# Second cross-attention: normalised rows in PSUM, mask products on row groups, scaling by ScalarE

## The chip, the cores and the metric

The kernel runs on one core of a Trainium2 chip. The metric is the device time of one execution in microseconds (us). Five engines with queues of their own take part: TensorE (PE, with PEld for its weight loads), VectorE (DVE), ScalarE (ACT), GpSimd (POOL) and SyncE (SP), which issues most transfers. They are ordered by semaphores that the program sets by hand.

## What is computed

Two blocks run on `x` of 4 x 1024 x 256. The first is a one-head cross-attention and a recurrent feed-forward part, the second a 16-head cross-attention and a quantised feed-forward part. The change lies in the second attention:

```python
x = x + _L1_xattn_ref(_layernorm(x), ctx_1024, ctx_1024, mask, Wq, Wk, Wv, Wo)

    q, k, v = split_heads(query @ Wq), split_heads(key @ Wk), split_heads(value @ Wv)
    scores = jnp.einsum('bhqd,bhkd->bhqk', q, k) / jnp.sqrt(64)
    scores = scores + mask                      # mask: (4, 1, 1, 77)
    attn = jax.nn.softmax(scores, axis=-1)
    ctx = jnp.einsum('bhqk,bhkd->bhqd', attn, v)
    hidden = ctx.transpose(0, 2, 1, 3).reshape(...) @ Wo
```

There are 77 keys, so a row of `x` has 16 x 77 = 1232 scores.

## The kernel before

The 4096 rows are 32 tiles of 128 rows (`NT = 32`). Query and key weights are folded beforehand into `G1`, value and output weights into `VW1`, each as a float16 pair of a high and a low part. A product of two such pairs takes three passes: high x high, high x low, low x high. The scores are cut into three head groups `HG` of 5, 5 and 6 heads, that is 385, 385 and 462 columns, one PSUM bank each; tiles take banks 0 to 2 and 3 to 5 in turn. `ADDMASK_STEPS` of DVE, made during the first block, split the scaled mask into three bfloat16 parts on rows 0 to 2 of `mask3`; the other 125 rows are zero.

The program is a list of steps `s`, and each engine has its own `step3(s)`, written out by hand; within an engine the order in the code is the order of execution. The work of one tile lies in several steps:

- ACT at step s - 2: `xn3`, the normalised rows in float32 (L995), then their float16 high part `x16` (L1000). DVE at step s - 1 makes the low part, `low_of_x` (L1351), with `xn3` and `x16` as inputs. SP transposes both into `xT3` (L587).
- PE at step s: `scores(q)` for the three groups, each 6 passes and then one product of `ones3` with `mask3` over all 128 rows. It waits for `xT3_ready` first.
- DVE at step s: `largest(q)` (L1372), `shift(q)` (L1382), `sums(q)` (L1390) and `reciprocals` (L1398) of the 16 sums. ACT at step s: `exps_by_head` (L952, then L958 for the 5 heads of group 0), `exps(1)` and `exps(2)` (L967).
- Step s + 1: POOL multiplies the reciprocals by a constant, `rec3s` (L737), waits for its own result, scales the probabilities (L720), makes the layer-norm factors (L749, L753, L756) and then the low parts `low(e)` (L729). ACT makes the high parts `high(e)` (L978). SP transposes high and low parts into `aT` (L596, L601).
- PE at step s + 2: 30 products of 256 columns with `VW1`, 20 after the high transpose has landed and 10 after the low one, into bank 6 or 7 in turn. DVE at step s + 3 adds the result to `x` (L1427), behind `largest(0)` and `low_of_x`, and then takes the statistics of the next norm (L1199).

In steps 3, 5 and 7 DVE also runs `row_scales`, and in steps 4, 6 and 8 ACT runs `integer_weights`, for the last feed-forward part.

L1616 is the helper `mm`, the line of every matmul below. The order of two semaphores matters for what follows: `rec3_ready` (reciprocals made, DVE) releases L737, and `x_after_attn3` (result added, DVE) releases the bank that the 30 products write.

Of the kernel before, what the change touches and what calls it, by code (L numbers as in the profile page):

```python
# [32 lines left out]
def two_block_kernel(nc, x, ctx_in, keep_mask, add_mask, Wq0, bq0, Wk0, bk0, Wv0, bv0, Wo0, bo0,  # L33
# [30 lines left out]
    BY_POOL, BY_VECTOR = (1, 2, 4, 5), (0, 3)  # L64
    WARM = 16
# [12 lines left out]
    with ExitStack() as ctx:  # L78
# [103 lines left out]
        mscale = col("mscale")  # L182
        nm3, nm4 = col("nm3"), col("nm4")
# [113 lines left out]
        xn3 = wk(D)  # L297
# [132 lines left out]
        ADDMASK_STEPS = 9  # L430
        full = NI - 1
# [93 lines left out]
        def _(sp):  # L525
# [8 lines left out]
            def load_x(t0_, t1_, s):  # L534
# [20 lines left out]
            load_small(am3[0:3, :], add_mask.rearrange("b x y k -> (b x y k)").rearrange("(a n) -> a n", a=1)  # L555
                       .to_broadcast([3, B * L]), s)
# [103 lines left out]
        def _(pool):  # L660
# [53 lines left out]
            def step3(s):  # L714
# [94 lines left out]
        def _(act):  # L809
# [136 lines left out]
            def step3(s):  # L946
# [32 lines left out]

                if is_tile(s):  # L980
                    exps_by_head()
# [84 lines left out]
        def _(dve):  # L1066
# [92 lines left out]
            def mask_step(k):  # L1159
# [3 lines left out]
                am, pieces, parts = am3[0:3, :], [p_[0:3, :] for p_ in am3p], [b_[0:3, :] for b_ in am3b]  # L1163
                if k == 0:
# [3 lines left out]
                    ins = v.tensor_scalar(am, am, LOWEST, mscale[0:3, :], ALU.max, ALU.mult)  # L1168
# [10 lines left out]
                elif k == 6:  # L1179
                    ins = v.tensor_scalar(am3r[0:3, :], parts[0], ident[0:3, 0:1], None, ALU.mult)  # L1180
                elif k == 7:
                    ins = v.scalar_tensor_tensor(pieces[2], parts[1], ident[0:3, 1:2], am3r[0:3, :], ALU.mult, ALU.add)
                else:
                    ins = v.scalar_tensor_tensor(mask3[0:3, :, :].rearrange("p b k -> p (b k)"), parts[2], ident[0:3, 2:3],
# [168 lines left out]
            def step3(s):  # L1353
# [61 lines left out]
                if s == NT:  # L1415
# [4 lines left out]
                    last_part(0, False)  # L1420
                if is_tile(s):
# [192 lines left out]
        def _(pe):  # L1614
# [162 lines left out]
            def step3(s):  # L1777
                n, i = n3, s - 2

                def scores(q):  # L1780
                    h0, nh = HG[q]
# [4 lines left out]
                    o_ = banks[3 * (s % 2) + q][:, 0:nh * L]  # L1786
                    for l, r in ((0, 0), (0, 1), (1, 0)):
                        for c in range(NC):
                            mm(o_, xT3[s % 2][:, l * NC + c, :], G1[r][:, batch(s), c, h0 * L:(h0 + nh) * L],
                               c == 0 and l + r == 0, False)  # L1790
                    mm(o_.rearrange("p (h k) -> p h k", h=nh), ones3[:, :],
                       mask3[:, batch(s):batch(s) + 1, :].to_broadcast([P, nh, L]), False, True)\
                        .then_inc(n["scores3_done"], 1)

                if is_tile(s):
                    pe.wait_ge(*landed("xT3_ready", s))
                    if s == 0:
                        pe.wait_ge(n1["relu_ready"], NT)
# [4 lines left out]
                    if s == 0:  # L1803
                        pe.wait_ge(n1["y2_ready"], NT)
                    scores(2)
                if i == NT - 1:
                    wait(pe, n["x_after_attn3"], i - 1)
                    o_ = banks[6 + i % 2][:, 0:D]
# [11 lines left out]
                elif is_tile(i):  # L1820
                    wait(pe, n["x_after_attn3"], i - 1)
# [3 lines left out]
                    o_ = banks[6 + i % 2][:, 0:D]  # L1825
# [110 lines left out]
```

## Time and profile before

| what | value |
|---|---|
| time, median of three runs | 557.0 us (556.02 to 558.12) |
| profiled execution | 556.58 us |
| its span, first to last instruction | 554.8 us |
| PE busy | 498.0 us, 90% of the span |
| DVE busy | 475.3 us, 86% |
| ACT busy | 383.6 us, 69% |
| POOL busy | 358.3 us, 65% |

The busy shares are means over stages of different kinds. The second attention fills the stretch from about 209 to 456 us; there the shares of all four engines are well above these means. The time of the profiled execution is 1.8 us above its span.

### The profile page before, as it was taken

To read this page: it belongs to the slowest core of one execution; us is meant where nothing else is said; L and a number is where in the kernel's file an instruction comes from. 1 tells how busy PE (TensorE), PEld (TensorE's weight loads), DVE (VectorE), ACT (ScalarE), POOL (GpSimd) and SP (SyncE) were. 2 spreads that over 40 slices of the span, in tenths; PEclk is the share of its full clock that TensorE was granted. 3 is DMA by queue.
4 is the path that set the end of the run, shared out by engine and by line. 5 is a ranking of instruction groups with operands and counts; after the bars stand their busy time and mean duration, and the time that the engine had idled before them with its cause. 6 is when DMAs were issued, how large, how long until landed. Compare 5 with 4: busy or idle time off the path is not lost.

```text
span 554.8 us, 11176 instructions
## 1 busy us (share of the span) xinstructions
PE 498.0 (90%) x3192; PEld 352.1 (63%) x3192; DVE 475.3 (86%) x1363; ACT 383.6 (69%) x1027; POOL 358.3 (65%) x490
## 2 busy tenths in 40 slices
PE   7988999999999977997998999999999956999395
PEld 5765777777787753665665666776767742333283
DVE  3888888999999968899998988998988855999695
ACT  2354455555656647699897888888988824999590
POOL 1024445555555554798888898998998942999230
PEclk9999999999999998999999999999999996999699
DMA  7940202022031255656688676566765541332398
GB/s 260 368 147 2 29 11 40 2 38 40 17 63 38 40 167 96 115 106 119 148 170 131 101 115 110 100 118 102 119 115 112 105 96 41 92 89 45 113 341 276
DMA packets 153157, 60.14 MB, mean 108 GB/s; under 512 B 136008, under 2 KB 148873, under 8 KB 153097
## 3 DMA queue, kind: packets, MB, share of 16 engines
q1 hardware_dynamic: 149189, 50.34, 43.2%
q0 software_dynamic: 3600, 8.91, 4.8%
q8 instruction: 26, 0.43, 0.3%
q14 instruction: 34, 0.28, 0.2%
q10 hardware_dynamic: 308, 0.18, 0.1%
HBM read 12.88 MB, written 4.19 MB: 31 GB/s over the span
## 4 chain that ended last, share of the span: by engine, by line
DVE 17%; POOL 11%; PE 10%; DMA 9%; ACT 5%; issue 5%; SPq 1%; DVEq 0%; POOLq 0%; ACTq 0%
PE bank L1616 10%; DMA work<-work 9%; POOL work L729 5%; DVE small L1532 3%; DVE small L1372 3%; POOL work L720 2%; ACT work L1062 2%; DVE arena L1527 2%; DVE work L1382 2%; POOL small L749 2%; DVE work L1351 1%; DVE small L1199 1%; ACT xn L934 1%; DVE x_sb L1427 1%; DVE work L1508 1%
## 5 line engine op out<-in xcount | busy, mean ns | idle before, releaser
L1616 PE MATMUL bank<-arena,work 128*128 128x256 f16 (+2 forms) x1536 | 225.3, 299 | 19.3 <-DMA work<-work 19.1
L1616 PEld LDWEIGHTS bank<-arena,work 128*128 128x128 f16 x1536 | 149.5, 98 | 81.0 <-DMA work<-work 17.0
L1616 PE MATMUL bank<-work 128*128 128x128 f32 (+3 forms) x704 | 124.6, 324 | 2.0 <-POOL work L688 2.0
L1616 PEld LDWEIGHTS bank<-work 128*128 128x128 f32 (+1 forms) x704 | 99.2, 192 | 10.3 <-POOL work L688 3.4
L729 POOL TENSOR_TENSOR work<-work 128x770 f16<-128x770 f32 (+1 forms) x62 | 82.9, 1358 | 0.4 <-ACT work L978 0.4
L720 POOL TENSOR_TENSOR work<-work,small 128x770 f32<-128x770 f32 (+1 forms) x63 | 79.9, 1288 | 2.8 <-DVE small L1418 0.2
L1372 DVE TENSOR_REDUCE small<-bank 128x5 f32<-128x385 f32 (+1 forms) x96 | 55.0, 573 | 11.7 <-PE bank L1616 11.4
L958 ACT ACTIVATE work<-bank,small 128x77 f32<-128x77 f32 x160 | 64.3, 415 | 1.1
L1199 DVE BATCH_NORM_STATS2 small<-x_sb 128x6 f32<-128x256 f32 x128 | 51.1, 416 | 1.7 <-DVE x_sb L1427 0.5
L967 ACT ACTIVATE work<-work,small 128x385 f32<-128x385 f32 x64 | 41.7, 651 | 9.3 <-DVE work L1382 9.0
L978 ACT ACTIVATE work<-work 128x770 f16<-128x770 f32 (+1 forms) x64 | 46.0, 719 | 2.1 <-DVE work L1412 1.4
L712 POOL TENSOR_TENSOR x_sb<-x_sb,sdrow 128x256 f32<-128x256 f32 x32 | 23.3, 728 | 32.7 <-DVE sdrow L1259 32.7
L1382 DVE TENSOR_TENSOR work<-bank,small 128x385 f32<-128x385 f32 x64 | 38.4, 600 | 6.4
L696 POOL TENSOR_TENSOR small<-small 128x2 f32<-128x2 f32 (+1 forms) x34 | 23.2, 682 | 28.7 <-DVE small L1303 25.8
L749 POOL TENSOR_TENSOR small<-small 128x2 f32<-128x2 f32 (+1 forms) x37 | 25.3, 684 | 24.6 <-DVE small L1449 20.8
L1390 DVE TENSOR_REDUCE small<-work 128x5 f32<-128x385 f32 x64 | 37.7, 589 | 1.6 <-ACT work L967 1.6
L1239 DVE SCALAR_TENSOR_TENSOR work<-work,small 128x128 f32<-128x128 f32 x128 | 36.6, 345 | 2.0 <-POOL work L682 1.4
L1616 PE MATMUL bank<-mask,ones 128*128 128x385 bf16 (+1 forms) x96 | 33.1, 345 | 0.0
L1616 PE MATMUL bank<-work,wuT 128*128 128x512 bf16 x96 | 30.0, 396 | 2.6 <-DVE arena L1527 2.6
L958 ACT ACTIVATION_READ_ACCUMULATOR work<-bank,small 128x1 f32 x160 | 32.2, 202 | 0.0
L1532 DVE TENSOR_REDUCE small<-arena 128x1 f32<-128x512 f32 x48 | 30.2, 677 | 2.1 <-POOL arena L790 1.8
L1616 PE MATMUL bank<-wdT,work 128*128 128x256 bf16 x192 | 24.6, 291 | 7.7 <-DMA work<-work 5.5
(181 smaller groups left out, 924.6 us busy)
## 6 DMA issues: line engine op xcount, KB each, us to landing
work<-work POOLq DMA_DIRECT2D x15, 384.0 KB, 4.1
out_x<-x_sb SPq DMA_DIRECT2D x7, 512.0 KB, 4.2
x_sb<-in_x SPq DMA_DIRECT2D x3, 1024.0 KB, 13.1
work<-work POOLq DMA_DIRECT2D x7, 256.0 KB, 2.3
work<-work SPq DMA_TRANSPOSE x105, 3.4
xn<-xn POOLq DMA_DIRECT2D x3, 384.0 KB, 2.8
arena<-in_L_xattn_Wk SPq DMA_DIRECT2D x1, 1024.0 KB, 9.8
arena<-in_L_xattn_Wq SPq DMA_DIRECT2D x1, 1024.0 KB, 12.2
```

The lines of the kernel that those rows point to most:

```text
L720: nc.gpsimd.tensor_tensor(part, part, rec3s[:, h0:h0 + nh].unsqueeze(2).to_broadcast([P, nh, L]), ALU.mult).then_inc(n["probs3_ready"], 1)
L729: nc.gpsimd.tensor_tensor(P16[i % 2][:, 1, cols_], es[i % 2][:, cols_], P16[i % 2][:, 0, cols_], ALU.subtract).then_inc(n["P16_ready"], 1)
L958: last = nc.scalar.activation(es[s % 2][:, h * L:(h + 1) * L], banks[3 * (s % 2)][:, h * L:(h + 1) * L], ACT.Exp, scale=unscale[:, 0:1], b ...
L967: nc.scalar.activation(part, part, ACT.Exp, scale=unscale[:, 0:1]).then_inc(n["exp3_done"], 1)
L978: nc.scalar.activation(P16[i % 2][:, 0, cols_], es[i % 2][:, cols_], ACT.Copy).then_inc(n["P16_high"], 1)
L1199: v.bn_stats(st, tile(i)).then_inc(n[tag + "_stats"], 1)
L1239: last = v.scalar_tensor_tensor(dst[:, c, :], dx[:, c, :], mu[:, c:c + 1], xT2[:, c, 0:P], ALU.mult, ALU.add)
L1372: v.tensor_reduce(mx3[:, h0:h0 + nh] if q else nmx, banks[3 * (s % 2) + q][:, 0:nh * L] .rearrange("p (h k) -> p h k", h=nh), AX.X, ALU.ma ...
L1382: v.tensor_tensor(es[s % 2][:, h0 * L:(h0 + nh) * L].rearrange("p (h k) -> p h k", h=nh), banks[3 * (s % 2) + q][:, 0:nh * L].rearrange("p ...
L1390: v.tensor_reduce(sum3[:, h0:h0 + nh], es[s % 2][:, h0 * L:(h0 + nh) * L] .rearrange("p (h k) -> p h k", h=nh), AX.X, ALU.add).then_inc(n[ ...
L1532: v.tensor_reduce(hmxv[:, g, m:m + 1], hT[:, m, bass.ds(g * GW, GW)], AX.X, ALU.max, apply_absolute_value=True).then_inc(n["hmax_ready"], 1)
L1616: return nc.tensor.matmul(o_, l, r, start=start, stop=stop)
```

## The change

`xn3` moves from SBUF to bank 7 of PSUM, and the 30 products of every tile go to bank 6 (`attn3`) instead of to 6 and 7 in turn, so that PE waits for `x_after_attn3` of the tile before (value `i`) and not of the one before that (`i - 1`). DVE's addition of the result goes to the head of its step, ahead of `largest(0)` and `low_of_x`. The mask lies on three sets of 32 rows (0 to 31, 32 to 63, 64 to 95), each of which holds the three parts; the product of group q reads set q alone, and all three are issued first in the step, ahead of the wait for `xT3_ready`. ACT makes `rec3s` at the head of its step, with the wait for `rec3_ready`; POOL keeps only the wait for `rec3_scaled`. Preparation: the mask is loaded to 96 rows instead of 3, and one reduction of 128x96 to 128x3 makes `pick`.

```diff
-        xn3 = wk(D)
+        xn3, attn3 = banks[7][:, 0:D], banks[6][:, 0:D]
...
                 elif is_tile(i):
-                    pool.wait_ge(n["rec3_ready"], i + 1)
-                    nc.gpsimd.tensor_scalar(rec3s, rec3, PROB_SCALE, None, ALU.mult).then_inc(n["rec3_scaled"], 1)
                     pool.wait_ge(n["rec3_scaled"], i + 1)
                     scale_probs(0)
...
+                if is_tile(i) and i < NT - 1:
+                    act.wait_ge(n["rec3_ready"], i + 1)
+                    wait(act, n["probs3_ready"], 2 * i)
+                    nc.scalar.activation(rec3s, rec3, ACT.Copy, scale=PROB_SCALE).then_inc(n["rec3_scaled"], 1)
                 if is_tile(s):
                     exps_by_head()
...
+                    v.tensor_reduce(pick, ident[:, 0:MASK_ROWS].rearrange("p (g r) -> p r g", g=len(HG))[:, 0:3, :], AX.X, ALU.add)
...
+                if is_tile(j):
+                    dve.wait_ge(n["attn3_out"], j + 1)
+                    v.scalar_tensor_tensor(tile(j), attn3, unscale[:, 1:2], tile(j), ALU.mult, ALU.add)\
+                        .then_inc(n["x_after_attn3"], 1)
                 if is_tile(s):
                     largest(0)
                 if is_tile(s + 1) and s != 0:
                     low_of_x(s + 1)
-                if is_tile(j):
-                    dve.wait_ge(n["attn3_out"], j + 1)
-                    v.scalar_tensor_tensor(tile(j), banks[6 + j % 2][:, 0:D], unscale[:, 1:2], tile(j), ALU.mult, ALU.add)\
-                        .then_inc(n["x_after_attn3"], 1)
...
+                    rows = slice(q * MR, (q + 1) * MR)
+                    mm(score_bank(q).rearrange("p (h k) -> p h k", h=nh), ones3[rows, :],
+                       mask3[rows, batch(s):batch(s) + 1, :].to_broadcast([MR, nh, L]), True, False)
...
+                elif is_tile(s):
                     if s == 1:
                         pe.wait_ge(n1["fold_low"], 2 * folds(U_LAST))
-                    scores(0)
-                    scores(1)
-                    if s == 0:
-                        pe.wait_ge(n1["y2_ready"], NT)
-                    scores(2)
+                    for q in range(len(HG)):
+                        mask(q)
+                    pe.wait_ge(*landed("xT3_ready", s))
+                    for q in range(len(HG)):
+                        scores(q)
...
-                    wait(pe, n["x_after_attn3"], i - 1)
+                    wait(pe, n["x_after_attn3"], i)
```

Three places show how the instructions move. On PE, one step of a tile in the middle of the attention; 128x385 and 128x462 are the column counts of the groups, `mask,ones` the mask products. Before:

```order
L1616 MATMUL bank<-arena,work 128x385 [waits exp3_heads,xT3_ready_0]
L1616 MATMUL bank<-arena,work 128x385 x5
L1616 MATMUL bank<-mask,ones 128x385
L1616 MATMUL bank<-arena,work 128x385 [waits scores3_shifted]
L1616 MATMUL bank<-arena,work 128x385 x5
L1616 MATMUL bank<-mask,ones 128x385
L1616 MATMUL bank<-arena,work 128x462 [waits scores3_shifted]
L1616 MATMUL bank<-arena,work 128x462 x5
L1616 MATMUL bank<-mask,ones 128x462
L1616 MATMUL bank<-arena,work 128x256 [waits aT_high_0,x_after_attn3]
L1616 MATMUL bank<-arena,work 128x256 x19
```

The same step of PE with the change (L1623 is the helper `mm` there):

```order
L1623 MATMUL bank<-mask,ones 128x385 [waits exp3_heads]
L1623 MATMUL bank<-mask,ones 128x385 [waits scores3_shifted]
L1623 MATMUL bank<-mask,ones 128x462 [waits scores3_shifted]
L1623 MATMUL bank<-arena,work 128x385 [waits xT3_ready_0]
L1623 MATMUL bank<-arena,work 128x385 x11
L1623 MATMUL bank<-arena,work 128x462 x6
L1623 MATMUL bank<-arena,work 128x256 [waits aT_high_0,x_after_attn3]
L1623 MATMUL bank<-arena,work 128x256 x19
```

The three mask products now stand together ahead of the wait for the transposed rows, where each stood behind the passes of its group. On DVE, the end of one step and the head of the next, before:

```order
L1398 RECIPROCAL small<-small 128x16 [waits rec3_scaled,exp3_heads,sum3_ready]
L1372 TENSOR_REDUCE small<-bank 128x5 [waits max3_scaled,scores3_done]
L1351 TENSOR_TENSOR work<-work 128x256 [waits x16_high]
L1427 SCALAR_TENSOR_TENSOR x_sb<-bank,small,x_sb 128x256 [waits attn3_out]
L1199 BN_STATS small<-x_sb 128x6
```

The same place of DVE with the change:

```order
L1405 RECIPROCAL small<-small 128x16 [waits rec3_scaled,exp3_heads,sum3_ready]
L1430 SCALAR_TENSOR_TENSOR x_sb<-bank,small,x_sb 128x256 [waits attn3_out]
L1379 TENSOR_REDUCE small<-bank 128x5 [waits max3_scaled,scores3_done]
L1358 TENSOR_TENSOR work<-bank,work 128x256 [waits x16_high]
L1206 BN_STATS small<-x_sb 128x6
```

The addition has gone ahead of `largest(0)`, and `low_of_x` has one input in a bank. On ACT, the end of one step and the head of the next, before:

```order
L995 ACTIVATE work<-x_sb,small 128x256 [waits x16_ready,ln3_shift]
L1000 ACTIVATE work<-work 128x256 [waits xT3_ready_0,xn3_ready]
L1006 ACTIVATE xn<-x_sb,small 128x256 [waits ln4_shift]
L952 ACTIVATE small<-small 128x5 [waits exp3_heads,max3_ready]
L958 ACTIVATE work,small<-bank,small 128x77 [waits P16_ready,rec3_ready,max3_scaled]
```

The same place of ACT with the change:

```order
L1000 ACTIVATE bank<-x_sb,small 128x256 [waits x16_ready,ln3_shift]
L1005 ACTIVATE work<-bank 128x256 [waits xT3_ready_0,xn3_ready]
L1011 ACTIVATE xn<-x_sb,small 128x256 [waits ln4_shift]
L984 ACTIVATE small<-small 128x16 [waits probs3_ready,rec3_ready]
L953 ACTIVATE small<-small 128x5 [waits exp3_heads,max3_ready]
```

One short activation, L984, stands between the norm of the next part and the exponentials, and `xn3` is written to and read from a bank.

## Rows read from the trace of the kernel before

**Rows 1.** Stage table, 309 to 444.2 us: busy time and instructions per engine, granted clock.

```profile
309.00:444.20 135.20, 132.84 (x969) 94.27 (x969) 120.38 (x319) 117.85 (x342) 125.76 (x152) 1.00 0.64 111
```

**Rows 2.** Timeline of PE, one step: start us, duration us, instruction.

```profile
360.32 0.33 PE L1616 MATMUL bank<-mask,ones 128*128 128x385 bf16 x1
360.49 1.15 PE L1616 MATMUL bank<-arena,work 128*128 128x385 f16 x6
...
362.80 0.36 PE L1616 MATMUL bank<-mask,ones 128*128 128x462 bf16 x1
363.00 4.42 PE L1616 MATMUL bank<-arena,work 128*128 128x256 f16 x36
367.26 0.33 PE L1616 MATMUL bank<-mask,ones 128*128 128x385 bf16 x1
```

**Rows 3.** Timeline of POOL, the same step.

```profile
360.90 0.26 POOL L737 TENSOR_SCALAR small<-small 128x16 f32<-128x16 f32 x1
361.25 2.58 POOL L720 TENSOR_TENSOR work<-work,small 128x770 f32<-128x770 f32 x2
...
365.06 2.67 POOL L729 TENSOR_TENSOR work<-work 128x770 f16<-128x770 f32 x2
367.83 0.26 POOL L737 TENSOR_SCALAR small<-small 128x16 f32<-128x16 f32 x1
```

**Rows 4.** Timelines of DVE and of ACT, the same step, idle time before in brackets.

```profile
360.06 0.25 DVE L1398 RECIPROCAL small<-small 128x16 f32<-128x16 f32 x1
360.69 0.56 DVE L1372 TENSOR_REDUCE small<-bank 128x5 f32<-128x385 f32 x1 [0.37 <-PE bank L1616]
...
361.49 0.48 DVE L1427 SCALAR_TENSOR_TENSOR x_sb<-bank,small,x_sb 128x256 f32<-128x256 f32 x1
...
360.21 0.59 ACT L1006 ACTIVATE xn<-x_sb,small 128x256 f32<-128x256 f32 x1
361.28 0.30 ACT L952 ACTIVATE small<-small 128x5 f32<-128x5 f32 x1 [0.48 <-DVE small L1372]
```

**Rows 5.** Timelines of PE in narrow windows, one fold: products of 64 rows.

```profile
194.78 0.81 PE L1616 MATMUL bank<-work 128*128 128x256 f32 x3
195.00 0.59 PE L1616 MATMUL bank<-work 128*128 128x256 f32 x2
195.52 0.53 PE L1616 MATMUL bank<-arena 64*128 64x308 f32 x2
195.89 0.43 PE L1616 MATMUL bank<-arena 64*128 64x308 f32 x2
196.24 0.48 PE L1616 MATMUL bank<-work 128*128 128x256 f32 x1
```

**Rows 6.** Groups by line and shape: count, then busy us and mean ns.

```profile
L1616 PEld LDWEIGHTS bank<-mask,ones 128*128 128x128 bf16 x96 | 9.5, 99 | 7.5 <-issue 0.3
...
L1616 PEld LDWEIGHTS bank<-arena 64*128 64x128 f32 x64 | 4.8, 184 | 7.1 <-issue 5.0 <-DVE arena L1221 2.1
```

**Rows 7.** DVE by line: duration in ns as min/median/max, start of first and last.

```profile
L1259 DVE SCALAR_TENSOR_TENSOR sdrow<-work,bank x32: 400/421/423, 43.5 to 209.4; 128x256 f32<-128x256 f32 x32
L1351 DVE TENSOR_TENSOR work<-work x32: 406/417/1637, 204.0 to 432.0; 128x256 f16<-128x256 f32 x32
```

**Rows 8.** Waits of PE, 208 to 446 us: total us, times, longest us.

```profile
PE bank L1616 <- DMA work<-work: 14.6, 14, 3.8
```

**Rows 9.** Timeline of PE, three of five such waits, first and last included.

```profile
285.28 1.15 PE L1616 MATMUL bank<-arena,work 128*128 128x385 f16 x6 [0.61 <-DMA work<-work]
...
293.05 2.25 PE L1616 MATMUL bank<-arena,work 128*128 128x256 f16 x16 [1.72 <-DMA work<-work]
...
344.36 2.25 PE L1616 MATMUL bank<-arena,work 128*128 128x256 f16 x16 [0.76 <-DMA work<-work]
```

**Rows 10.** Chain that ended last, ahead of these waits: start us, length us.

```profile
280.04 1.50 DVE work L1351
```

**Rows 11.** Timeline of PE at the end of the attention.

```profile
452.91 2.79 PE L1616 MATMUL bank<-arena,work 128*128 128x256 f16 x24 [1.82 <-DMA work<-work]
```

More of the change, by code:

```diff
@@ L1162, in mask_step @@
                 wait(dve, a_, k)
-                am, pieces, parts = am3[0:3, :], [p_[0:3, :] for p_ in am3p], [b_[0:3, :] for b_ in am3b]
+                rows = slice(0, MASK_ROWS)
+                am, pieces, parts = am3[rows, :], [p_[rows, :] for p_ in am3p], [b_[rows, :] for b_ in am3b]
                 if k == 0:
@@ L1167, in mask_step @@
                     dve.wait_ge(n0["small_loaded"], 48)
[L1168 removed]
+                    v.tensor_reduce(pick, ident[:, 0:MASK_ROWS].rearrange("p (g r) -> p r g", g=len(HG))[:, 0:3, :], AX.X, ALU.add)
+                    ins = v.tensor_scalar(am, am, LOWEST, mscale[rows, :], ALU.max, ALU.mult)
                 elif k == 1:
@@ L1179, in mask_step @@
                 elif k == 6:
-                    ins = v.tensor_scalar(am3r[0:3, :], parts[0], ident[0:3, 0:1], None, ALU.mult)
+                    ins = v.tensor_scalar(am3r[rows, :], parts[0], pick[rows, 0:1], None, ALU.mult)
                 elif k == 7:
-                    ins = v.scalar_tensor_tensor(pieces[2], parts[1], ident[0:3, 1:2], am3r[0:3, :], ALU.mult, ALU.add)
+                    ins = v.scalar_tensor_tensor(pieces[2], parts[1], pick[rows, 1:2], am3r[rows, :], ALU.mult, ALU.add)
                 else:
-                    ins = v.scalar_tensor_tensor(mask3[0:3, :, :].rearrange("p b k -> p (b k)"), parts[2], ident[0:3, 2:3],
+                    ins = v.scalar_tensor_tensor(mask3[rows, :, :].rearrange("p b k -> p (b k)"), parts[2], pick[rows, 2:3],
                                                  pieces[2], ALU.mult, ALU.add)
@@ L1778, in step3, with score_bank, mask @@
                 n, i = n3, s - 2
-                def scores(q):
-                    h0, nh = HG[q]
+                def score_bank(q):
+                    return banks[3 * (s % 2) + q][:, 0:HG[q][1] * L]
+                def mask(q):
+                    nh = HG[q][1]
                     if q == 0:
@@ L1788, in scores @@
                         for c in range(NC):
[L1789 to L1795, printed above, removed]
-                    pe.wait_ge(*landed("xT3_ready", s))
-                    if s == 0:
-                        pe.wait_ge(n1["relu_ready"], NT)
+                            last = mm(score_bank(q), xT3[s % 2][:, l * NC + c, :], G1[r][:, batch(s), c, h0 * L:(h0 + nh) * L],
+                                      False, l == 1 and c == NC - 1)
@@ L1799, in step3 @@
+                    last.then_inc(n["scores3_done"], 1)
+                if s == 0:
+                    pe.wait_ge(n1["relu_ready"], NT)
+                    mask(0)
+                    mask(1)
+                    pe.wait_ge(*landed("xT3_ready", s))
+                    scores(0)
+                    scores(1)
+                    pe.wait_ge(n1["y2_ready"], NT)
+                    mask(2)
+                    scores(2)
+                elif is_tile(s):
                     if s == 1:
                         pe.wait_ge(n1["fold_low"], 2 * folds(U_LAST))
-                    scores(0)
@@ L1820, in step3 @@
                 elif is_tile(i):
-                    wait(pe, n["x_after_attn3"], i - 1)
+                    wait(pe, n["x_after_attn3"], i)
                     if i == 0:
```

15 lines of the change are left out of this document (9 added, 6 removed).

## The prediction

> **What bounds the kernel now.** I read the stage table first, then one step of the second attention in the timelines of PE, POOL, DVE and ACT, then the waits and the chain of waits around the slow steps. In the long even stretch of the attention PE is busy 132.84 of 135.20 us at a granted clock of 1.00, the upper of its two levels, and POOL 125.76, while DVE and ACT reach 120.38 and 117.85 [rows 1]. So the pace there is PE's. One step of the timeline says the same: from one mask product to the mask product of the next tile it is 367.26 - 360.32 = 6.94 us, and no row between has idle time before it [rows 2]. POOL's step is as long, 367.83 - 360.90 = 6.93, with gaps of about 0.1 only [rows 3]: PE cannot become faster for long unless POOL does too. DVE idles 0.37 before `largest(0)`, waiting for PE, and ACT 0.48 before it can start the exponentials [rows 4].
>
> Not all steps are that even. After its first wait of 3.8 us PE waits 14.6 - 3.8 = 10.8 us more for transposes, 13 times [rows 8].
>
> **The mask products.** In a step the three mask products take the engine for 0.17 us twice and 0.20 once (the spacing of the starts: 360.32 to 360.49, 362.80 to 363.00), 0.53 in all [rows 2]. What they take as three products of 32 rows side by side, the trace shows only for products of 64 rows, in the folds. There the two halves start together (x2 at 195.52, x2 at 195.89), so row groups do overlap [rows 5]. The crossing has a price. Three products of 256 columns last 0.81 together and the last two of them 0.59, so they are spaced 0.22, one alone lasts 0.37, and the last starts at 195.22; the 64-row pair could start at 195.44 and starts at 195.52, 0.08 late. The first pair lasts 0.53 and the second 0.43: 0.10 for weights that were not loaded ahead. On the way out a pair of 308 columns needs 0.22 x 308 / 256 = 0.26; the next product starts 0.35 behind it, 0.09 late, and lasts 0.48 in place of 0.37, 0.11 again. That is 0.17 of gaps and 0.21 of weights. The weights there are float32 and load in 184 ns; those of the mask load in 99 [rows 6]. I take a quarter of the weights' part, 0.05, because a load half as long has half as much to show and part of that fits into the gap. The block then costs 0.20 (the longest of the three) + 0.17 + 0.05 = 0.42 and saves 0.11 a tile. The ends are far apart: 0.20 without any crossing (saves 0.33), 0.58 with the full price of the folds (costs 0.05), and 0.53 + 0.22 = 0.75 if groups of 32 rows run one after another (costs 0.22). I stay near the folds, since these are the only products on row groups in the trace. Thirty tiles give **-3.3 us**.
>
> The page "TensorEngine Tiling (Array Packing)" of the Trainium skill, section Tiling Modes, says that a change of the tiling mode drains TensorE. The trace agrees, with 0.08 on the way in and 0.09 on the way out. By that rule alone, with nothing of the weights hidden behind the drain, the term is not -3.3 but thirty times 0.05, +1.5, and the time is that of the first rival below.
>
> The products also stand ahead of the wait for the transposed rows now. Their own waits (exponentials and shifts of the tile two before) are long over, and only the same step's passes queue behind them. Where the rows are late, the block disappears in the wait. I count that against the next part, not twice.
>
> **`low_of_x` with one input in PSUM.** L1351 takes 0.417 us in the median and up to 1.637 [rows 7]. The profile shows the long ones as busy, not as waiting; both inputs are in SBUF, and POOL's L720 starts at the same place of the step [rows 3, 4]. L1259, as wide, with one input in a bank and one in SBUF, runs among POOL's work of the first block 32 times and never takes more than 0.423 [rows 7]. So I take 0.42 for the new instruction and no long ones; the ends are 0.40 and, if a bank does not protect it, today's 1.64. What a long one is worth shows in the chain of waits: it has 1.50 us of L1351 at 280.04 [rows 10], then the statistics behind it, POOL's norm factors and POOL's low parts. PE then waits 0.61 at 285.28 for rows and 1.72 at 293.05 for low parts. There are five such waits with a long L1351 ahead of them, the last of 0.76 at 344.36, and they make 3.7 of the 10.8 us [rows 9]. The instruction of 1.50 is 1.08 longer than the median, and POOL gains a further 0.35 (below), so the 1.72 falls to about 0.3 and the others go, less some slow landings that remain: **-3.0 us**, between 0 and -3.7.
>
> **Reciprocals scaled by ACT.** POOL loses L737, 0.26, the gap before it (365.06 + 2.67 = 367.73 to 367.83, 0.10) and most of the gap behind it (361.16 to 361.25, 0.09): 6.93 becomes about 6.5 [rows 3]. On its own this gives nothing, since PE sets 6.94; it is what lets POOL follow. ACT gets one short activation, nearest to L952 with 0.30 [rows 4]. It lies in ACT's 0.48 of idle time, between L1006, which ends at 360.80, and L952. L720 can start at about 361.1 + 0.1, where it starts at 361.25 today. The wait for the reciprocals, over at 360.31, is added on ACT; behind it queue the exponentials, and they wait for the later `largest(0)` of DVE anyway. Without that cover it would cost 0.30 a tile, 9 us. Price: 0.
>
> **One bank for the result, and the addition first.** DVE's 0.48 of L1427 moves into its idle 0.37; PE's scores of group 0 end later too, by 0.42 - 0.17 = 0.25, as all three mask products now precede them, so the idle time holds it [rows 4]. PE needs the addition only at its products of 256 columns, which start at 363.00 [rows 2]; DVE would make it at about 360.3 to 360.8, 2.2 us of cover. At the very end the last tile's first products wait for the addition of the tile before, but PE idles 1.82 us behind them for the next transfer [rows 11]. In steps 3, 5 and 7 DVE carries the row scales and has no idle time, so 0.48 goes in front of the exponentials: at most 1.4 us, of which I take **+0.8**. The exponentials start 0.25 later against PE's scores in every step; no row in the even stretch shows PE waiting for the high parts, so this is 0 unless the transposes land late.
>
> **Preparation.** One more reduction on DVE, nearest to L1398's 0.25 [rows 4], once in the first block: 0, at most +0.3. The load of the mask grows to 96 rows and is first read in step 4 of the first block, by DVE: 0.
>
> **Sum.** -3.3 - 3.0 + 0.8 = -5.5 us against the profiled 556.58 us (span 554.8 and 1.8 around it), so 551.1. The median shown is 0.4 above the profiled execution, and against it I say **551.5**.
>
> **Rivals** (all against the median).
> *The crossing eats the saving.* PE drains and shows its weights at both ends at the full price of the folds: 0.58 a block, 1.5 - 3.0 + 0.8 = -0.7, 556.3. For it: the folds pay this every time. The page of the Trainium skill on tiling, named above, leads here too. Against it: their weights take twice the time to load.
> *The other side: groups of 32 rows do not overlap.* The three products follow one another, 0.75 to 0.91 a block, 0.22 to 0.38 more a tile: 6.6 to 11.4 - 3.0 + 0.8 = +4.4 to +9.2, 561.4 to 566.2. For it: three groups of 32 occur nowhere in the trace. Against it: halves of 64 start together. It decides from a block of 0.53 + 2.2 / 30 = 0.60 on; there the gain is gone.
> *The crossing is free.* With a block near 0.20 the step falls until the next engine holds it: ACT has 6.94 - 0.48 + 0.30 = 6.76 at most and DVE 6.94 - 0.37 = 6.57, so about 6.65. Thirty times -0.29 is -8.7, with the rest -10.9: 546.
> *The long L1351 stay*, because they come from something else than its inputs: -3.3 + 0.8, 554.5.
>
> **How the numbers follow.** My forecast has 0.48, the crossing that eats the saving 0.20, the long L1351 that stay 0.08, the serial groups 0.15, the free crossing 0.09. The forecast's own range is 549 to 554.5: the stall term may be 3 us smaller, and a block 0.08 cheaper gives 2.5 more. The range from 547 to 561 leaves out the serial case and the free one, about 0.2 with what the others put outside. A difference of 0.5%, 2.8 us, is about what a measurement of this kernel can tell from no change. Faster (under 554.2): 0.42 of the forecast, 0.09 of the free crossing and 0.05 of the next two, 0.56. Slower (over 559.8): the serial groups and 0.01 of the first rival, 0.16. The rest, 0.28, is the same.
>
> **What would show it.** In the timeline of PE three mask products that start within 0.02 us of each other and a step of about 6.83; three starts 0.17 apart would show the serial case, a gap of over 0.3 before the first passes the first rival. `low_of_x` should never take more than 0.45. PE's waits for transposes should fall from 14.6 to about 11.6. POOL should show idle time before L720, released by ACT. The forecast fails if ACT, with the added activation, becomes the one whom DVE and POOL wait for, or if the later high parts make PE wait for their transposes.

## The result and the profile after

The changed kernel takes 553.37 us in the median of 13 runs (551.97 to 554.74), the kernel before 555.87 beside it (13 runs, 554.19 to 558.12): ratio 0.9953, interval 0.9936 to 0.9971, so 2.6 us were gained where 5.5 were forecast. In a second comparison (below) the same kernel gave 0.9931, 3.8 us. The profiled execution took 552.02 us, its span is 550.2.

One step of PE, then the same step in a narrower window (columns: start us, duration us, instruction):

```profile
355.12 0.37 PE L1623 MATMUL bank<-mask,ones 32*128 32x385 bf16 x3
355.42 6.58 PE L1623 MATMUL bank<-arena,work 128*128 128x385 f16 x48
361.94 0.37 PE L1623 MATMUL bank<-mask,ones 32*128 32x385 bf16 x3
...
358.57 0.49 PE L1623 MATMUL bank<-arena,work 128*128 128x256 f16 x3
```

The three mask products make one row of 0.37 us, so they do run side by side, and the passes start 0.30 behind them. The step is 361.94 - 355.12 = 6.82, where it was 6.94 [rows 2]. Without mask products it would be 6.94 - 0.53 = 6.41, so the block costs 0.41, its way in and out included.

POOL, DVE and ACT in the same step:

```profile
353.63 2.67 POOL L732 TENSOR_TENSOR work<-work 128x770 f16<-128x770 f32 x2 [0.16 <-ACT work L979]
356.63 2.39 POOL L723 TENSOR_TENSOR work<-work,small 128x770 f32<-128x770 f32 x2 [0.34 <-ACT small L984]
...
355.80 0.25 DVE L1405 RECIPROCAL small<-small 128x16 f32<-128x16 f32 x1
355.97 0.39 DVE L1430 SCALAR_TENSOR_TENSOR x_sb<-bank,small,x_sb 128x256 f32<-128x256 f32 x1
356.61 0.56 DVE L1379 TENSOR_REDUCE small<-bank 128x5 f32<-128x385 f32 x1 [0.26 <-PE bank L1623]
357.09 0.41 DVE L1358 TENSOR_TENSOR work<-bank,work 128x256 f16<-128x256 f32 x1
...
356.36 0.20 ACT L984 ACTIVATE small<-small 128x16 f32<-128x16 f32 x1
357.21 0.30 ACT L953 ACTIVATE small<-small 128x5 f32<-128x5 f32 x1 [0.65 <-DVE small L1379]
```

POOL has idle time now and waits for ACT's reciprocals. DVE makes the addition (L1430) and still waits 0.26 for the passes of group 0; ACT has its new activation (L984) and still 0.65 to spare before the exponentials [rows 3, 4 before].

`low_of_x` (its duration as min/median/max in ns) has no long instruction any more, where it reached 1637 [rows 7]:

```profile
L1358 DVE TENSOR_TENSOR work<-bank,work x32: 408/414/425, 204.7 to 426.2; 128x256 f16<-128x256 f32 x32
```

PE's waits between 208 and 446 us (total, times, longest), and a selection of them from the timeline:

```profile
PE bank L1623 <- DMA work<-work: 14.6, 13, 3.3
...
PE bank L1623 <- DVE x_sb L1430: 0.8, 1, 0.8
```

```profile
248.00 3.45 PE L1623 MATMUL bank<-arena,work 128*128 128x256 f16 x30 [0.78 <-DVE x_sb L1430]
...
365.85 3.44 PE L1623 MATMUL bank<-arena,work 128*128 128x256 f16 x30 [0.30 <-DMA work<-work]
...
430.90 1.26 PE L1623 MATMUL bank<-arena,work 128*128 128x256 f16 x10 [0.86 <-DMA work<-work]
442.07 3.43 PE L1623 MATMUL bank<-arena,work 128*128 128x256 f16 x30 [3.08 <-DMA work<-work]
446.09 2.68 PE L1623 MATMUL bank<-arena,work 128*128 128x256 f16 x23 [0.58 <-DVE x_sb L1430]
450.42 0.94 PE L1623 MATMUL bank<-arena,work 128*128 128x256 f16 x7 [1.65 <-DMA work<-work]
```

The 14.6 is the same figure as before [rows 8], and a trap. The attention ends earlier, and the wait of 3.08 at 442.07, for the last tile's transposes, now lies inside the window; before, its counterpart stands at 446.99, outside. Without it 11.5 us are left, 3.1 less (0.5 of that lies in the first wait, 3.3 for 3.8). What is new is the wait of 0.78 for the addition and waits like that of 0.30 at 365.85, ahead of the first 30 products of a tile: for high parts, which stop PE in one of 19 steps of the even stretch before and in two after, 0.53 us together. The other two waits of that stretch are for low parts, 0.86 at 430.90 and this one:

```profile
326.63 1.27 PE L1623 MATMUL bank<-arena,work 128*128 128x256 f16 x10 [0.75 <-DMA work<-work]
```

So step, block and stalls all came out as forecast in the trace, whose execution is 556.58 - 552.02 = 4.6 us shorter. But the kernel before was profiled in one of its longer executions (0.7 above its median), the changed one 1.35 below its median. The medians are what counts, and they miss 3 us. In the traces the attention, from its first product to its last, takes 246.9 us before and 242.4 in both traces of the changed kernel. Of the kernel before there is one trace only, so how typical its waits are, and how much of the missing 3 us lies there, stays open.

### The profile page after: what moved, and what is told of

The parts are those of the page before. It is cut to its first block and busy times, and to the rows that moved or that the text cites. A ratio compares the mean times of both kernels' runs of the same rounds, so it can differ in the third digit from the quotient of the medians.

```text
span 550.2 us, 11176 instructions
## 1 busy us (share of the span) xinstructions
PE 494.8 (90%) x3192; PEld 343.9 (62%) x3192; DVE 466.5 (85%) x1364; ACT 379.9 (69%) x1058; POOL 346.1 (63%) x459
## 5 line engine op out<-in xcount | busy, mean ns | idle before, releaser
L1623 PE MATMUL bank<-arena,work 128*128 128x256 f16 (+2 forms) x1536 | 216.5, 299 | 17.7 <-DMA work<-work 16.2
L1623 PEld LDWEIGHTS bank<-arena,work 128*128 128x128 f16 x1536 | 147.3, 98 | 84.5 <-issue 14.5
L1623 PE MATMUL bank<-work 128*128 128x128 f32 (+3 forms) x704 | 124.2, 324 | 2.0 <-POOL work L691 2.0
L1623 PEld LDWEIGHTS bank<-work 128*128 128x128 f32 (+1 forms) x704 | 99.0, 191 | 10.1 <-POOL work L691 3.4
L723 POOL TENSOR_TENSOR work<-work,small 128x770 f32<-128x770 f32 (+1 forms) x63 | 76.2, 1230 | 17.8 <-ACT small L984 17.4
L732 POOL TENSOR_TENSOR work<-work 128x770 f16<-128x770 f32 (+1 forms) x62 | 82.8, 1357 | 6.3 <-ACT work L979 6.1
L979 ACT ACTIVATE work<-work 128x770 f16<-128x770 f32 (+1 forms) x64 | 46.0, 719 | 2.2 <-DVE work L1419 1.4
L1623 PE MATMUL bank<-work,wuT 128*128 128x512 bf16 x96 | 29.5, 390 | 2.6 <-DVE arena L1534 2.6
L1623 PE MATMUL bank<-wdT,work 128*128 128x256 bf16 x192 | 24.9, 293 | 7.6 <-DMA work<-work 5.5
L1623 PE MATMUL bank<-work,wgT 128*128 128x512 bf16 x96 | 29.8, 393 | 1.2 <-DMA work<-work 0.7
```

The lines of the kernel that those rows point to most:

```text
L723: nc.gpsimd.tensor_tensor(part, part, rec3s[:, h0:h0 + nh].unsqueeze(2).to_broadcast([P, nh, L]), ALU.mult).then_inc(n["probs3_ready"], 1)
L732: nc.gpsimd.tensor_tensor(P16[i % 2][:, 1, cols_], es[i % 2][:, cols_], P16[i % 2][:, 0, cols_], ALU.subtract).then_inc(n["P16_ready"], 1)
L979: nc.scalar.activation(P16[i % 2][:, 0, cols_], es[i % 2][:, cols_], ACT.Copy).then_inc(n["P16_high"], 1)
L1623: return nc.tensor.matmul(o_, l, r, start=start, stop=stop)
```

## The experiments

Three theories stood against each other. **A**: POOL's step has to become shorter together with PE's. **B**: PE alone sets the pace. **C**, formed after the first four runs: the place of the mask products costs something. ACT makes the high parts of a tile only behind the exponentials of group 0 of the next tile, and these wait for that group's passes. So the high parts must be made and transposed between the end of PE's passes for group 0 and PE's first product of the result one step later. The low parts are on the same chain, as POOL's L732 waits for ACT's high parts (L979, in the rows above). Of the old mask products two stood inside this distance; in the change all three stand ahead of group 0, outside it.

**Mask products alone.** The kernel before with sets of 32 rows, ahead of the passes, as in the change; the rest of the diff left out. Against the changed kernel:

```diff
-        xn3, attn3 = banks[7][:, 0:D], banks[6][:, 0:D]
+        xn3 = wk(D)
...
+                    nc.gpsimd.tensor_scalar(rec3s, rec3, PROB_SCALE, None, ALU.mult).then_inc(n["rec3_scaled"], 1)
...
-                    wait(pe, n["x_after_attn3"], i)
-                    o_ = attn3
+                    wait(pe, n["x_after_attn3"], i - 1)
+                    o_ = banks[6 + i % 2][:, 0:D]
```

> The kernel before with the mask products alone changed: three sets of 32 rows, ahead of the passes; the normalised x stays in SBUF, POOL scales the reciprocals, the result alternates between two banks and the addition stays behind the first maximum. Theory A (PE's block and POOL's step go together): the block costs 0.30 instead of 0.53 of PE's engine, 0.12 less in the step of 6.94, but POOL's step of 6.93 with its scaling of the reciprocals stays, so at most 0.02 a step is gained, 0.3 to 0.6 us in all: ratio to before 0.999, 555.3 us where before is 555.9, and the step stays at 6.93. Theory B (PE alone set the pace): thirty times 0.12, -3.6 us, ratio 0.9935.

Measured: 557.41 against 555.72 us, ratio 1.0033 (1.0012 to 1.0053), slower. Both expectations missed. PE waits in the even stretch (300 to 436 us, the window of all the rows on waits below) for

```profile
PE bank L1621 <- DMA work<-work: 5.6, 6, 1.2
```

against 3.0 in 6 waits of the kernel before in that window. With `low_of_x` left in SBUF, the new mask products only bring more waiting, and not through more long `low_of_x`: four of the 32 take over 0.6 us here, eight in the kernel before.

**Everything but the mask products.**

```diff
-                    for q in range(len(HG)):
-                        mask(q)
...
+                    mm(o_.rearrange("p (h k) -> p h k", h=nh), ones3[:, :],
+                       mask3[:, batch(s):batch(s) + 1, :].to_broadcast([P, nh, L]), False, True)\
+                        .then_inc(n["scores3_done"], 1)
```

> The changed kernel with the mask products as they were (three full products behind the passes), everything else as changed. If low_of_x with an operand in PSUM takes away waits of PE for transposes worth 3.0 us, as forecast, and the addition first costs 0.8: before - 2.2, ratio 0.996. If those waits were slow landings of transposes that stay (theory A): before + 0 to 0.8, ratio 1.000 to 1.0015. The step is 6.94 in both.

Measured: 551.39, ratio 0.9915 (0.9895 to 0.9934). Both expectations missed. It is faster than the whole change by the first comparison (0.9953), 2.1 us; against the second (0.9931) the intervals overlap. PE's new mask products gain nothing as they stand. Stage row of this kernel (length, busy time and instructions of PE, PEld, DVE, ACT, POOL, then the granted clock), and behind it the changed kernel's row of the same stretch:

```profile
309.00:440.00 131.00, 130.63 (x960) 93.31 (x957) 116.02 (x315) 114.43 (x356) 117.28 (x131) 1.00 0.63 113
```

```profile
309.00:440.00 131.00, 127.77 (x953) 87.63 (x950) 115.56 (x313) 113.72 (x355) 116.33 (x131) 1.00 0.63 112
```

With the old products PE is busy 130.63 of 131 us and waits for no transpose; with the new ones it is busy 127.77. Of its 3.2 us of idle time 1.0 is the start of the last tile's wait, from 438.99 on; the rest is waiting in the even stretch. Timelines of PE and SP in this kernel, and of SP in the changed one:

```profile
352.63 4.42 PE L1623 MATMUL bank<-arena,work 128*128 128x256 f16 x36
...
348.13 1.35 SPq L599 DMA_TRANSPOSE work<-work  x1
```

```profile
354.55 1.33 SPq L599 DMA_TRANSPOSE work<-work  x1
```

From the issue of the high parts to PE's first product of the result there are 352.63 - 348.13 = 4.50 us here, and in the changed kernel 358.57 - 354.55 = 4.02.

**The normalised x in SBUF again.**

```diff
-        xn3, attn3 = banks[7][:, 0:D], banks[6][:, 0:D]
+        xn3, attn3 = wk(D), banks[6][:, 0:D]
```

> The changed kernel with the normalised x in SBUF again; the result stays in one bank and the addition first. The forecast's term: low_of_x shows long instructions again, up to 1.6, and PE's waits rise by 3, so the changed kernel + 3.0, ratio to before 1.001. Rival: POOL no longer scales the reciprocals, and is idle elsewhere when low_of_x runs, or has the slack to swallow the long ones: the changed kernel + 0 to 0.7, ratio 0.9955 to 0.9965.

Measured: 564.33, ratio 1.0161 (1.0126 to 1.0195), 11.5 us above the changed kernel. Both expectations were far too low. `low_of_x` in this kernel by line, and one instance in the timelines of DVE and POOL:

```profile
L1358 DVE TENSOR_TENSOR work<-work x32: 406/422/1729, 205.4 to 436.7; 128x256 f16<-128x256 f32 x32
```

```profile
349.15 1.73 DVE L1358 TENSOR_TENSOR work<-work 128x256 f16<-128x256 f32 x1
...
349.12 2.58 POOL L723 TENSOR_TENSOR work<-work,small 128x770 f32<-128x770 f32 x2 [0.58 <-ACT small L984]
```

POOL begins L723 at 349.12, DVE begins `low_of_x` at 349.15 and takes 1.73 instead of 0.41. The change's other edits move the two to the same place of the step. So the long instructions are a collision of DVE with POOL, and with an operand in PSUM they are gone. The page "SBUF — State Buffer" of the Trainium skill, section Who interferes with whom, has the rule: a DVE instruction with two SBUF inputs contends with a GpSimd instruction that reads SBUF, and the order of issue decides who blocks. These rows agree: POOL began 0.03 us ahead, and DVE's instruction is the long one. Over 0.6 us are 15 of the 32 here, 8 in the kernel before and none in the changed one.

**POOL scales the reciprocals again.**

```diff
+                    pool.wait_ge(n["rec3_ready"], i + 1)
+                    nc.gpsimd.tensor_scalar(rec3s, rec3, PROB_SCALE, None, ALU.mult).then_inc(n["rec3_scaled"], 1)
...
-                    nc.scalar.activation(rec3s, rec3, ACT.Copy, scale=PROB_SCALE).then_inc(n["rec3_scaled"], 1)
```

> The changed kernel with POOL scaling the reciprocals again (0.26 and the gap of 0.1 on POOL, one activation of 0.20 less on ACT). Theory A: POOL's step is 6.9 again and PE's 6.82 can't be kept; thirty times 0.08 to 0.11: the changed kernel + 2.4 to 3.3, ratio to before 1.000, with PE waiting for low parts in most steps. Rival (ACT's activation is what delays POOL and the low parts): no slower than the changed kernel, ratio 0.9945.

Measured: 552.38, ratio 0.9934 (0.9908 to 0.996): no slower than the changed kernel. Theory A falls. POOL's timeline in this kernel:

```profile
343.23 0.26 POOL L740 TENSOR_SCALAR small<-small 128x16 f32<-128x16 f32 x1
343.57 2.40 POOL L723 TENSOR_TENSOR work<-work,small 128x770 f32<-128x770 f32 x2
...
350.05 0.26 POOL L740 TENSOR_SCALAR small<-small 128x16 f32<-128x16 f32 x1
```

POOL keeps up at 350.05 - 343.23 = 6.82 with L740 in its step. L723 takes 2.40 where it took 2.58 [rows 3] against an SBUF `low_of_x`: POOL's step of 6.93 was no floor, part of it was the same collision.

**Masks of the next tile ahead of the products of the result.** This puts the short block inside the distance.

```diff
                 elif is_tile(i):
+                    if is_tile(s + 1):
+                        for q in range(len(HG)):
+                            mask(q, s + 1)
                     wait(pe, n["x_after_attn3"], i)
```

> The changed kernel with the three mask products of the next tile between the passes of this tile and the products of the result, in place of ahead of the next passes. Theory C (distance): what the high parts must fit in is PE's time from the end of group 0's passes to the first product of the result one step later; it is 6.82 + 3.15 - 1.20 = 8.77 us in the changed kernel, 6.94 + 3.66 - 1.32 = 9.28 with full products behind the passes, and 9.07 here, at the same step of 6.82. The high parts' margin before PE grows from about 0.45 to 0.75, the waits of the even stretch (2.1 us) mostly go: the changed kernel - 2 to -4, ratio to before 0.988 to 0.992. Rival (what the row groups cost lies in the groups themselves, or late transposes stop PE wherever the block stands): as the changed kernel, 0.995.

Measured: 549.05 against 555.37, ratio 0.9891 (0.9871 to 0.9912), 3.4 us faster than the changed kernel by its first comparison and 2.2 by its second, as theory C said. Timelines of PE and SP in this kernel, and its waits, the changed kernel's behind them:

```profile
344.20 0.37 PE L1623 MATMUL bank<-mask,ones 32*128 32x385 bf16 x3
344.51 6.58 PE L1623 MATMUL bank<-arena,work 128*128 128x256 f16 x48
351.03 0.37 PE L1623 MATMUL bank<-mask,ones 32*128 32x385 bf16 x3
...
340.10 1.34 SPq L599 DMA_TRANSPOSE work<-work  x1
```

```profile
PE bank L1623 <- DMA work<-work: 1.1, 4, 0.3
```

```profile
PE bank L1623 <- DMA work<-work: 2.1, 4, 0.9
```

The step is 351.03 - 344.20 = 6.83, as short as in the changed kernel, and from issue to first product there are 344.51 - 340.10 = 4.41 us. The waits of the stretch are 1.1 instead of 2.1 (1.7 in the second trace of the changed kernel); the rest of the gain stands in no row on waits.

**Full products, ahead of the passes.** The new place without row groups.

```diff
-                    mm(score_bank(q).rearrange("p (h k) -> p h k", h=nh), ones3[rows, :],
-                       mask3[rows, batch(s):batch(s) + 1, :].to_broadcast([MR, nh, L]), True, False)
+                    mm(score_bank(q).rearrange("p (h k) -> p h k", h=nh), ones3[:, :],
+                       mask3[:, batch(s):batch(s) + 1, :].to_broadcast([P, nh, L]), True, False)
```

> The changed kernel with full mask products of 128 rows, but ahead of the passes as in the change. Theory C: step 6.94, distance 6.94 + 3.15 - 1.20 = 8.89 instead of 9.28, so waits for high parts come back as in the changed kernel and the shorter block is lost: the changed kernel + 2 to 3.6, ratio to before 0.999 to 1.002. Rival (the row groups, not their place, cost the time): as with full products behind the passes, 0.9915.

Measured: 553.12, ratio 0.9968 (0.9953 to 0.9983). The rival (0.9915) is out: only the place differs from the run without the new masks, and it costs 0.0053, 2.9 us. PE's waits for transposes in the even stretch are 0.9 us here and none there, in an execution that lies 1.6 below this kernel's median; the rest of the 2.9 was not traced to a wait. The cost is less than theory C had expected, and the row groups in this place are worth only 0.8 to 2.1 us (0.9953 and 0.9931 against 0.9968, the intervals overlap or touch).

**The PSUM operand alone.** The kernel before with `xn3` in bank 7 and so the result in bank 6; masks, POOL's scaling and the addition at their old places. Against the kernel before:

```diff
-        xn3 = wk(D)
+        xn3, attn3 = banks[7][:, 0:D], banks[6][:, 0:D]
...
-                    wait(pe, n["x_after_attn3"], i - 1)
-                    o_ = banks[6 + i % 2][:, 0:D]
+                    wait(pe, n["x_after_attn3"], i)
+                    o_ = attn3
```

> The kernel before with the normalised x in a PSUM bank, and so the result in one bank; mask products, POOL's scaling and the place of the addition as before. The nine long low_of_x, together 6.75 us over the median, go. Forecast's term: 3.0 us less waiting, ratio to before 0.9945. Rival (the stall was one of several reasons in the same steps, POOL's step of 6.93 leaves nothing to recover with): 0 to -1, ratio 0.998 to 1.000. A second rival, from the run with x in SBUF: the whole gain of the run without the row groups is this, 0.9915.

Measured: 551.98, ratio 0.9941 (0.9919 to 0.9963): 3.3 us, the forecast's -3.0. Its waits for transposes in the even stretch are 0.7 instead of 3.0:

```profile
PE bank L1621 <- DMA work<-work: 0.7, 2, 0.4
```

**The addition late again.**

```diff
-                if is_tile(j):
-                    dve.wait_ge(n["attn3_out"], j + 1)
-                    v.scalar_tensor_tensor(tile(j), attn3, unscale[:, 1:2], tile(j), ALU.mult, ALU.add)\
-                        .then_inc(n["x_after_attn3"], 1)
                 if is_tile(s):
                     largest(0)
                 if is_tile(s + 1) and s != 0:
                     low_of_x(s + 1)
+                if is_tile(j):
+                    dve.wait_ge(n["attn3_out"], j + 1)
+                    v.scalar_tensor_tensor(tile(j), attn3, unscale[:, 1:2], tile(j), ALU.mult, ALU.add)\
+                        .then_inc(n["x_after_attn3"], 1)
```

> The changed kernel with the addition behind largest(0) and low_of_x again. In the even stretch DVE waits 0.26 for the passes of group 0 behind the addition, so the exponentials can't start earlier: no difference there. In the steps with row scales they start 0.4 earlier: 0 to -1.2 us, ratio to before 0.9935 to 0.9955. Rival (the addition sits on the chain of the high parts in every step): the changed kernel - 2 or more, 0.991 or less, with the waits for high parts gone.

Measured: 553.54, ratio 0.9967 (0.994 to 0.9995), not to be told from the changed kernel; the expected 0.9935 to 0.9955 lies lower, its upper part within the interval. The rival is out: in the even stretch the addition is not on the chain. There DVE waits for PE in front of `largest(0)` just the same, here without the addition ahead of it:

```profile
354.33 0.56 DVE L1379 TENSOR_REDUCE small<-bank 128x5 f32<-128x385 f32 x1 [0.29 <-PE bank L1623]
```

Ahead of the even stretch it is another matter. PE waits for the late addition twice, in an execution 3.0 us above this kernel's median:

```profile
249.65 5.12 PE L1623 MATMUL bank<-arena,work 128*128 128x256 f16 x30 [1.94 <-DVE x_sb L1434]
...
267.42 5.12 PE L1623 MATMUL bank<-arena,work 128*128 128x256 f16 x30 [2.29 <-DVE x_sb L1434]
```

Behind each wait the granted clock leaves the upper of its two levels for a time: it is 0.66 from 249.70 to 254.70 and 0.67 from 267.40 to 272.50, with 1.00, the upper level, from 254.80 to 266.00. So the 30 products take 5.12 us where the changed kernel, behind its wait of 0.78 at 248.00, takes 3.45. The two waits and the lower clock make 7.6 us here. The median shows no such difference.

**Masks ahead of the result's products, POOL scaling.** The edits of the two runs together, here the second:

```diff
+                    nc.gpsimd.tensor_scalar(rec3s, rec3, PROB_SCALE, None, ALU.mult).then_inc(n["rec3_scaled"], 1)
...
-                    nc.scalar.activation(rec3s, rec3, ACT.Copy, scale=PROB_SCALE).then_inc(n["rec3_scaled"], 1)
```

> The masks of the next tile ahead of the result's products, and POOL scales the reciprocals again. Theory C: the distance is that of the run with the masks there, 9.07 us, and POOL is idle some 0.4 us a step, so 0.26 more on POOL fits into 6.82: as that run, ratio to before 0.988 to 0.991. Rival (POOL at 6.9 holds the step): thirty times 0.1, 0.9945.

Measured: 549.11 against 555.61, ratio 0.9881 (0.9852 to 0.9909). Who scales makes no difference here either. This and the run with ACT scaling are the fastest versions found, 6 to 6.6 us under the kernel before and 2.2 to 4.0 under the change as it stands.

**Full products ahead of the result's products.** Against the run with the short block there:

```diff
-                    mm(banks[3 * (s % 2) + q][:, 0:nh * L].rearrange("p (h k) -> p h k", h=nh), ones3[rows, :],
-                       mask3[rows, batch(s):batch(s) + 1, :].to_broadcast([MR, nh, L]), True, False)
+                    mm(banks[3 * (s % 2) + q][:, 0:nh * L].rearrange("p (h k) -> p h k", h=nh), ones3[:, :],
+                       mask3[:, batch(s):batch(s) + 1, :].to_broadcast([P, nh, L]), True, False)
```

> Full mask products of 128 rows at the place ahead of the result's products: the block costs 0.53 instead of 0.30, the step is 6.94, the distance 6.94 + 3.68 - 1.20 = 9.4. Theory C: no waits in the even stretch, but thirty times 0.12 more than with row groups at this place, less about 1 for the waits that these still have: ratio to before 0.992 to 0.9955. Rival (the shorter block is worth nothing in any place, PE not being the bound): 0.989.

Measured: 552.25, ratio 0.9941 (0.9921 to 0.9961): at this place the row groups are worth 0.9941 - 0.9891 = 0.0050, 2.8 us. The step:

```profile
344.43 0.69 PE L1623 MATMUL bank<-mask,ones 128*128 128x385 bf16 x3
344.96 6.57 PE L1623 MATMUL bank<-arena,work 128*128 128x256 f16 x48
351.37 0.69 PE L1623 MATMUL bank<-mask,ones 128*128 128x385 bf16 x3
```

A block of 0.53 and a step of 6.94. PE sets the pace where nothing is late.

**The three products apart.** Each directly ahead of its own group's passes.

```diff
                     for q in range(len(HG)):
                         mask(q)
-                    pe.wait_ge(*landed("xT3_ready", s))
-                    for q in range(len(HG)):
+                        if q == 0:
+                            pe.wait_ge(*landed("xT3_ready", s))
                         scores(q)
```

> The changed kernel with each product of 32 rows directly ahead of its own group's passes: the three no longer overlap and each pays the way in and out. If a crossing costs what the block of three costs beyond its longest product, 0.30 - 0.20 = 0.10, each takes 0.27 to 0.30, 0.84 a step in place of 0.30: step 7.36, thirty times 0.54, the changed kernel + 16 less the waits that disappear (2 to 4), ratio to before 1.018 to 1.021. If there is no crossing to pay, each takes what a full product takes, step 6.95, ratio 0.997.

Measured: 565.74, ratio 1.0182 (1.0148 to 1.0215), as the theory of a crossing said.

```profile
340.28 0.33 PE L1623 MATMUL bank<-mask,ones 32*128 32x385 bf16 x1
340.55 1.15 PE L1623 MATMUL bank<-arena,work 128*128 128x385 f16 x6
341.63 0.33 PE L1623 MATMUL bank<-mask,ones 32*128 32x385 bf16 x1
...
342.99 0.37 PE L1623 MATMUL bank<-mask,ones 32*128 32x462 bf16 x1
343.29 4.62 PE L1623 MATMUL bank<-arena,work 128*128 128x462 f16 x36
347.84 0.33 PE L1623 MATMUL bank<-mask,ones 32*128 32x385 bf16 x1
```

The step is 347.84 - 340.28 = 7.56. Less the 6.41 without masks, three products cost 1.15, of which 0.53 is what full ones take: 0.21 for each excursion to row groups and back. The block of three has one, 0.41 - 0.20 = 0.21. Two ways to the same price. (The expected step was 7.36, from the way in alone, 0.10; the way out is as much again.)

**The changed kernel once more.**

> The changed kernel once more, on the chip of the others, for a second profile: ratio to before 0.9935 to 0.997, step 6.82, transposes that land 4 to 5.5 us after their issue every 35 us or so, and PE waiting at those.

Measured: 551.82, ratio 0.9931 (0.9908 to 0.9953), just under the expected range, with 1.7 us of waits for transposes in the even stretch:

```profile
PE bank L1623 <- DMA work<-work: 1.7, 4, 0.9
```

## Why the prediction was half right

**The mask block** was sized right: 0.41 measured for 0.42, a step of 6.82 for 6.83. The crossing that eats the saving, the serial groups and the free crossing are all out: one excursion costs 0.21, between the free case and the full price of the folds. The page "TensorEngine Tiling (Array Packing)" of the Trainium skill, section Tiling Modes, says that changing the mode drains TensorE; the rows agree, and the drain with its weights is 0.21 a time. Thirty times 0.11 is 3.3; the row groups bring 2.8 us ahead of the result's products; ahead of the passes, where the change has them, 0.8 to 2.1 are left.

**`low_of_x` in PSUM** was right in sign, size and cause: 3.3 us by itself for the 3.0 forecast, waits 3.1 less in the profile, never over 0.425. The prediction had only observed that L1351 is long beside POOL's work; the collision itself was shown by the run in SBUF. What it overlooked is that the other edits would have brought more and longer collisions (15 of 32 instead of 8), 11.5 us: the PSUM operand carries the change.

**ACT's reciprocals** cost 0, as said, and bring 0. The step "it is what lets POOL follow" is wrong: POOL follows at 6.82 with its own scaling.

**One bank and the addition first** were to cost 0.8. The trace shows one wait of 0.78 at 248.00 and, at the end, 0.58 + 1.65 in place of 1.82 [rows 11]; against that, the run with both edits and the old masks is not slower than PSUM alone (0.9915 and 0.9941). With the addition late PE waits 4.2 us for it in the trace above. So the addition first can save time in the steps with row scales; what the two edits cost together is small, and its sign stays open.

**The step that failed** is the last of that part: "The exponentials start 0.25 later against PE's scores in every step; no row in the even stretch shows PE waiting for the high parts, so this is 0 unless the transposes land late." They do land late, and the kernel before already had such a row in that stretch:

```profile
327.38 4.42 PE L1616 MATMUL bank<-arena,work 128*128 128x256 f16 x36 [0.60 <-DMA work<-work]
```

The term is not 0 but 2.9 us (0.9915 to 0.9968, only the place of full products changed). The other two pairs that differ in the place give 1.5 (0.9968 to 0.9941, full products, the intervals overlap) and 2.2 to 3.4 (row groups), so the sign is shown and the size is loose. From run to run the change reads: PSUM -3.3, ACT and the addition -1.4 (within the intervals), the place +2.9, the row groups -0.8 (or -2.1), together the measured -2.6 (or -3.8). The prediction named this as what would make it fail, and then took the even rows for the whole. It also measured the delay against the wrong thing: what counts is PE's time from the passes of group 0 to its next first product of the result. Moving the products of groups 1 and 2 ahead takes their 0.37 out of it, and the shorter step another 0.12: 4.50 - 4.02 = 0.48. The prediction looked at the high parts alone; in the changed kernel the low parts, later on the same chain, make 1.6 of the 2.1 us of waiting in the even stretch.

How little this is against a late landing shows in two transposes of high parts, one in the run with the old masks and one in the changed kernel. The first in the timelines of SP and PE, and in the DMA part of its window (issues, us to landing):

```profile
362.01 1.33 SPq L599 DMA_TRANSPOSE work<-work  x1
...
366.59 0.60 PE L1623 MATMUL bank<-arena,work 128*128 128x256 f16 x4
```

```profile
work<-work SPq DMA_TRANSPOSE x1, 4.4
```

The second, in the timeline of SP and the DMA part; its product is the one at 365.85 above, with 0.30 of waiting:

```profile
361.37 1.34 SPq L599 DMA_TRANSPOSE work<-work  x1
```

```profile
work<-work SPq DMA_TRANSPOSE x1, 4.3
```

A landing of 4.4 us fits into 4.5; one of 4.3 does not fit into 4.02.

## What to carry to other kernels

Work on the bottleneck engine that is not on a chain is still worth a place: put it between the product that starts the chain and the product that needs its end, where it gives the chain time, and not ahead of the first, where it only delays it. Here the place was worth 1.5 to 3.4 us. Before costing a move at nothing, measure the margin of what comes behind it (issue to use) against the slow landings in the trace, not against the usual ones. When two edits move instructions of DVE and POOL, look whether two SBUF reads of theirs now meet.

## What the runs showed of the hardware

The collision costs both sides: DVE's instruction up to 1.73 us for 0.41, POOL's L723 2.58 for 2.40. An excursion to groups of 32 rows and back costs 0.21 us with bfloat16 weights, whether one product or three use it. Transposes of high parts land 3.5 to 3.6 us after their issue in the median, but 4.1 to 5.0 in three to seven of the 18 to 20 steps between 300 and 436 us, in all eleven traces with the PSUM operand; single ones of low parts take over 5. What delays them was not tried and stays open. Why full products ahead of the result's products (0.9941) are not as fast as full products behind the passes (0.9915) is open too; the intervals overlap.
